# New order of products, halved gamma and diagonal turning in the head of an attention, layer norm and GRU kernel

### Which function is being tuned?

```python
def _L0_cond_ref(inputs, layer_idx, rms_weight, query_vectors, Wk, Wo, ln_gamma, ln_beta):
    ...
    block_repr = inputs.reshape(B, n_blocks, block_size, H).sum(axis=2)
    keys = jnp.einsum('bnh,kh->bnk', block_repr, Wk)
    rms = jnp.sqrt(jnp.mean(keys * keys, axis=-1, keepdims=True) + EPS)
    keys = keys / rms * rms_weight
    q = query_vectors[layer_idx]
    scores = jnp.einsum('bnh,h->bn', keys, q)
    attn = jax.nn.softmax(scores, axis=-1)
    attended = jnp.einsum('bn,bnh->bh', attn, block_repr)
    attended = jnp.broadcast_to(attended[:, None, :], (B, S, H))
    proj = jnp.einsum('bsh,kh->bsk', attended, Wo)
    x = inputs + proj
    mu = jnp.mean(x, axis=-1, keepdims=True)
    var = jnp.mean((x - mu) ** 2, axis=-1, keepdims=True)
    out = (x - mu) / jnp.sqrt(var + EPS) * ln_gamma + ln_beta
    return out
...
    def cell(h, x):
        gi = x @ W_ih + b_ih
        gh = h @ W_hh + b_hh
        i_r, i_z, i_n = jnp.split(gi, 3, axis=-1)
        h_r, h_z, h_n = jnp.split(gh, 3, axis=-1)
        r = jax.nn.sigmoid(i_r + h_r)
        z = jax.nn.sigmoid(i_z + h_z)
        n = jnp.tanh(i_n + r * h_n)
        h_new = (1.0 - z) * n + z * h
        return (h_new, h_new)
...
    x = x + _L0_cond_ref(x, 1, ...)
    x = x + _L1_cond_ref(cond_2048, x, ...)
    return x
```

### Which lines change?

The beta spread, the identity products of tiles 0 and 1, the score product and the warming products change places or go. Gamma's spread over the partitions and its copy are done in two halves of 256 columns. The loads of h0, b_ih and b_hh move from ScalarE's queue to SyncE's queue, behind w_ih. For tiles 0 and 1 the turned x1 is made in PSUM as a sum of two products, xb turned by the identity, and (x + proj - mean) * gamma turned by a diagonal matrix that holds 1/std; x1 itself is made on VectorE later, after tiles 2 and 3. The attention product for tiles 2 and 3 is split in two halves of columns: one after the turning of tiles 0 and 1, one inside products(0) behind its reset gate. VectorE's small initial copies come after the norming.

```diff
-WARM = (14, 2, 3, 9, 11, 7, 28)
+WARM = (14, 28)
...
+        row_scales = add[:, SLOTS - 2:SLOTS, 0:P]
...
-        y_banks = [p_rn[1], p_rn[2], p_z[4]]
-        turn_banks = [p_z[3], p_rn[1], p_z[3], p_rn[2]]
+        y_banks = [p_rn[1], p_rn[2]]
+        gamma_banks = [p_z[4], p_rn[0]]
+        turn_banks = [p_z[3], p_z[0], p_z[3], p_rn[2]]
...
                 for c in range(C):
                     sp.dma_start(wih_sb[:, c, :], w_ih[c * P:c * P + P, :]).then_inc(wih_in, 16)
+                sp.dma_start(h0_sb[:], h0).then_inc(bias_in, 16)
+                sp.dma_start(bih_sb[:], b_ih).then_inc(bias_in, 16)
+                sp.dma_start(bhh_sb[:], b_hh).then_inc(bias_in, 16)
                 for c in range(C):
...
-                act.dma_start(h0_sb[:], h0).then_inc(bias_in, 16)
-                act.dma_start(bih_sb[:], b_ih).then_inc(bias_in, 16)
-                act.dma_start(bhh_sb[:], b_hh).then_inc(bias_in, 16)
-
...
-                act.wait_ge(gamma_wide, 1)
-                act.copy(gamma_b[:], y_banks[2][:]).then_inc(norm_in, 16)
+                act.activation(root[:], eps_col[:], ACT.Sqrt)
+
+                def gamma_out(half):
+                    cols = slice(half * L, half * L + L)
+                    act.wait_ge(gamma_wide, half + 1)
+                    act.copy(gamma_b[:, cols], gamma_banks[half][:, cols]).then_inc(gamma_ready, 1)
...
-                def deviations(n):
-                    act.wait_ge(mv_ready, n + 2)
-                    act.activation(std[:, 0, n:n + 2], mv[:, n:n + 2, 1], ACT.Sqrt, bias=eps_col[:]
+                def deviations(n, tiles):
+                    act.wait_ge(mv_ready, n + tiles)
+                    act.activation(std[:, 0, n:n + tiles], mv[:, n:n + tiles, 1], ACT.Sqrt, bias=eps_col[:]
                                    ).then_inc(std_ready, 1)
 
-                deviations(0)
+                def scales(n):
+                    act.wait_ge(rstd_ready, n + 1)
+                    act.activation(row_scales[:, n, :], ident[:], ACT.Copy, scale=std[:, 1, n:n + 1]
+                                   ).then_inc(scales_ready, 1)
+
+                gamma_out(0)
+                deviations(0, 1)
+                gamma_out(1)
+                scales(0)
+                deviations(1, 1)
+                scales(1)
                 for n in range(N // SEGS):
                     x1_out(n)
-                deviations(2)
+                deviations(2, 2)
...
+                def summed(n):
+                    dve.wait_ge(proj_done, 4)
+                    dve.tensor_tensor(y[:, n, :], p_x[1][:], x_sb[:, n, :], ALU.add).then_inc(y_ready, 1)
+
+                def spread(m):
+
+                    if m < N // SEGS:
+                        dve.wait_ge(proj_done, m + 1)
+                    else:
+                        dve.wait_ge(y_ready, m - 1)
+                    dve.bn_stats(stats[:, m, :], y_of(m)).then_inc(stats_ready, 1)
+
+                def moments(m):
+                    dve.wait_ge(stats_ready, m + 1)
+                    dve.bn_aggr(mv[:, m, :], stats[:, m, :]).then_inc(mv_ready, 1)
+
+                def inverse(n, tiles, turn):
+                    dve.wait_ge(std_ready, turn)
+                    dve.reciprocal(std[:, 1, n:n + tiles], std[:, 0, n:n + tiles]).then_inc(rstd_ready, 1)
+
+                def centred(m):
+                    dve.wait_ge(gamma_ready, 2)
+                    dve.wait_ge(mv_ready, m + 1)
+                    dve.scalar_tensor_tensor(out=y[:, m, :], in0=y_of(m), scalar=mv[:, m, 0:1], in1=gamma_b[:],
+                                             op0=ALU.subtract, op1=ALU.mult).then_inc(xg_ready, 1)
+
+                def scaled(m):
+                    dve.wait_ge(rstd_ready, min(m, N // SEGS) + 1)
+                    dve.wait_ge(xg_ready, m + 1)
+                    dve.wait_ge(xb_ready, m + 1)
+                    dve.scalar_tensor_tensor(out=x1[:, m, :], in0=y[:, m, :], scalar=std[:, 1, m:m + 1],
+                                             in1=xb[:, m, :], op0=ALU.mult, op1=ALU.add).then_inc(x1_ready, 1)
+
+                spread(0)
+                moments(0)
+                spread(1)
+                inverse(0, 1, 1)
+                moments(1)
+                centred(0)
+                inverse(1, 1, 2)
+                centred(1)
+                summed(2)
+                summed(3)
+                spread(2)
+                spread(3)
+                moments(2)
+                moments(3)
+                inverse(2, 2, 3)
+                for m in range(N // SEGS, N):
+                    centred(m)
+                    scaled(m)
+                for m in range(N // SEGS):
+                    scaled(m)
+
                 dve.wait_ge(bias_in, 48)
...
-                def summed(n):
-                    dve.wait_ge(proj_done, 3)
-                    dve.tensor_tensor(y[:, n, :], p_x[1][:], x_sb[:, n, :], ALU.add).then_inc(y_ready, 1)
...
-                def normed(n):
-
-                    dve.wait_ge(std_ready, n // 2 + 1)
-                    dve.reciprocal(std[:, 1, n:n + 2], std[:, 0, n:n + 2]).then_inc(rstd_ready, 1)
-                    dve.wait_ge(norm_in, 48)
-                    dve.wait_ge(mv_ready, n + 2)
-                    for m in (n, n + 1):
-                        dve.scalar_tensor_tensor(out=y[:, m, :], in0=y_of(m), scalar=mv[:, m, 0:1],
-                                                 in1=gamma_b[:], op0=ALU.subtract, op1=ALU.mult).then_inc(xg_ready, 1)
-                        dve.wait_ge(rstd_ready, n // 2 + 1)
-                        dve.wait_ge(xg_ready, m + 1)
-                        dve.wait_ge(xb_ready, m + 1)
-                        dve.scalar_tensor_tensor(out=x1[:, m, :], in0=y[:, m, :], scalar=std[:, 1, m:m + 1],
-                                                 in1=xb[:, m, :], op0=ALU.mult, op1=ALU.add).then_inc(x1_ready, 1)
-
-                moments(0)
-                normed(0)
-                summed(2)
-                summed(3)
-                moments(2)
-                normed(2)
...
                     pe.wait_ge(x_in[n], 16)
                     last = pe.matmul(p_x[1][0:SUM_BLOCKS, :], sel[:, n, :], x_sb[:, n, :], start=(n == 0),
                                      stop=(n == N - 1))
+                    if n == 2:
+                        pe.wait_ge(id_made, 1)
+                        pe.matmul(y_banks[0][:], ident[:], x_sb[:, 0, :], start=True, stop=False)
                 last.then_inc(rows_done, 1)
-                pe.wait_ge(id_made, 1)
-                pe.matmul(y_banks[0][:], ident[:], x_sb[:, 0, :], start=True, stop=False)
+                pe.matmul(y_banks[1][:], ident[:], x_sb[:, 1, :], start=True, stop=False)
                 pe.wait_ge(rows_out, 1)
                 for c in range(C):
                     last = pe.transpose(p_x[0][:, c * SUM_BLOCKS:c * SUM_BLOCKS + SUM_BLOCKS], block_rows[:, c:D:C],
@@ -757,8 +791,6 @@
                 last.then_inc(br_done, 1)
                 pe.wait_ge(norm_in, 32)
                 pe.matmul(p_z[0][:], ones_row[:], norm_rows[:, 0, :], start=True, stop=True).then_inc(beta_wide, 1)
-                pe.matmul(y_banks[1][:], ident[:], x_sb[:, 1, :], start=True, stop=False)
-                warm(WARM[1])
                 pe.wait_ge(br_ready, 1)
                 pe.wait_ge(wk_in, 16)
                 for c in range(C):
@@ -768,7 +800,7 @@
 
                 pe.wait_ge(wo_in, 16)
                 for c in range(C):
-                    if c == C - 1:
+                    if c == C // 2:
                         pe.wait_ge(score_wide, 1)
                         pe.matmul(p_x[0][:, 64:64 + SUM_BLOCKS], score_b[:], ident[0:SUM_BLOCKS, 0:SUM_BLOCKS],
                                   start=True, stop=True).then_inc(score_out, 1)
@@ -777,20 +809,46 @@
                 last.then_inc(values_done, 1)
                 pe.wait_ge(exp_made, 1)
                 pe.transpose(p_x[0][0:SUM_BLOCKS, 128:128 + P], soft[:, 2, :], ident[:]).then_inc(exp_turned, 1)
-                pe.matmul(y_banks[2][:], ones_row[:], norm_rows[:, 1, :], start=True, stop=True
-                          ).then_inc(gamma_wide, 1)
+
+                def gamma_spread(half):
+                    cols = slice(half * L, half * L + L)
+                    pe.matmul(gamma_banks[half][:, cols], ones_row[:], norm_rows[:, 1, cols], start=True, stop=True
+                              ).then_inc(gamma_wide, 1)
+
+                gamma_spread(0)
                 pe.wait_ge(values_out, 1)
                 pe.wait_ge(exp_ready, 1)
                 for n in range(2):
                     pe.matmul(y_banks[n][:], exp_rows[:], values[:], start=False, stop=True).then_inc(proj_done, 1)
-                    warm(WARM[2 + n], p_z[0])
-                pe.wait_ge(key_sq, 1)
-                pe.wait_ge(key_dot, 1)
-                pe.matmul(p_x[1][:], exp_rows[:], values[:], start=True, stop=True).then_inc(proj_done, 1)
-                warm(WARM[4])
+                gamma_spread(1)
```

(62 more changed lines are left out.)

### What does the profiler show before the change?

One profiled execution on the slowest core, in us unless ns is written; L12 is line 12 of the kernel. 1 busy time (PEld: TensorE's weight loads), 2 busy tenths in 40 slices (PEclk: granted clock), 3 DMA queues, 4 the chain that ended last, 5 costly groups with the idle time before them and its releaser, 6 DMA issues.

```text
span 228.6 us, 4979 instructions; the slowest of 8 cores (227.4 to 228.6 us)
## 1 busy us (share of the span) xinstructions
PE 219.2 (96%) x1656; PEld 179.4 (79%) x1656; DVE 174.9 (77%) x389; ACT 162.7 (71%) x479; POOL 113.5 (50%) x164
## 2 busy tenths in 40 slices
PE   8699999999999999999999999889999999999992
PEld 3132688888888888888888888768888888888781
DVE  3054794158776899999999876678888888888886
ACT  2105346266857887877876787987899988989983
POOL 2000002122224355445444379797788878788972
PEclk9999999999999999999999999999999999999999
DMA  6999980000000000000000000000000000000013
GB/s 125 265 310 330 330 298 6 0 3 0 1 0 0 3 0 3 3 4 0 0 3 0 3 0 3 3 0 3 0 1 4 0 3 0 6 0 0 3 46 138
DMA packets 3084, 10.84 MB, mean 47 GB/s; under 512 B 738, under 2 KB 738, under 8 KB 2804
## 3 DMA queue, kind: packets, MB, share of 16 engines
q1 hardware_dynamic: 2592, 10.49, 14.3%
q10 hardware_dynamic: 468, 0.05, 0.2%
HBM read 9.49 MB, written 1.05 MB: 46 GB/s over the span
## 4 chain that ended last, share of the span: by engine, by line
PE 76%; POOL 4%; ACT 3%; DVE 2%; issue 2%; ACTq 0%; POOLq 0%; DVEq 0%
PE p_rn L897 25%; PE p_z L897 12%; PE p_rn L865 12%; PE p_z L865 6%; PE p_rn L855 3%; PE p_rn L857 3%; PE p_rn L884 3%; PE p_rn L886 3%; PE p_rn L877 2%; PE p_z L877 2%; PE p_z L855 1%; PE p_z L857 1%; POOL d L341 1%; POOL add L331 1%; POOL wih_sb L323 1%
## 5 line engine op out<-in xcount | busy, mean ns | idle before, releaser
L331 POOL TENSOR_TENSOR add<-wo_sb,x_sb 128x256 f32<-128x256 f32 x88 | 64.4, 734 | 53.8 <-ACT x_sb L467 40.2
L897 PE MATMUL p_rn<-d,whh 128*128 128x256 f16 x320 | 55.1, 273 | 1.0 <-POOL d L341 0.6
L897 PE MATMUL p_rn<-h,whh 128*128 128x256 f16 x256 | 43.9, 273 | 0.0
L897 PE MATMUL p_z<-d,whh 128*128 128x256 f16 x160 | 43.6, 272 | 0.0
L432 ACT ACTIVATE wk_sb<-p_rn 128x256 f32<-128x256 f32 x76 | 29.1, 383 | 14.3 <-PE p_rn L897 12.1
L467 ACT ACTIVATE x_sb<-p_rn 128x256 f32<-128x256 f32 x88 | 33.6, 382 | 4.3 <-DVE p_rn L662 2.3
L897 PEld LDWEIGHTS p_rn<-d,whh 128*128 128x128 f16 x320 | 30.8, 98 | 6.0 <-POOL d L341 2.0
L662 DVE TENSOR_TENSOR p_rn<-p_rn,gi 128x256 f32<-128x256 f32 x80 | 34.0, 425 | 1.8
L897 PE MATMUL p_z<-h,whh 128*128 128x256 f16 x128 | 34.9, 272 | 0.0
L689 DVE TENSOR_TENSOR_SCAN h_cur<-p_z,h_cur,add 128x256 f32<-128x256 f32 x40 | 29.6, 747 | 5.3 <-POOL add L331 5.2
L689 DVE TENSOR_TENSOR_SCAN h<-p_z,h,add 128x256 f16<-128x256 f32 x40 | 29.8, 746 | 3.4 <-POOL add L331 3.3
(11 more groups left out here) (167 smaller groups left out, 382.2 us busy)
## 6 DMA issues: line engine op xcount, KB each, us to landing
wih_sb<-w_ih SPq DMA_DIRECT2D x4, 768.0 KB, 16.9
whh_sb<-w_hh SPq DMA_DIRECT2D x4, 768.0 KB, 23.0
x_sb<-x SPq DMA_DIRECT2D x4, 256.0 KB, 4.6
wk_sb<-wkT SPq DMA_DIRECT2D x1, 1024.0 KB, 10.0
wo_sb<-woT SPq DMA_DIRECT2D x1, 1024.0 KB, 14.0
out<-xb SPq DMA_DIRECT2D x4, 256.0 KB, 2.1
q_b<-q ACTq DMA_DIRECT2D x1, 16.0 KB
rw_b<-rms_w ACTq DMA_DIRECT2D x1, 16.0 KB
```

What stands on the lines that cost most here:

```text
L331: pool.tensor_tensor(add[:, i % SLOTS, :], zc[:, i % SLOTS, :], nt[:, i % SLOTS, :], ALU.mult).then_inc(add_ready, 1)
L897: last = pe.matmul(places[g], whh16[:, h, columns(g)], states_of(i, h)[:, h, s], start=False, stop=(n == C - 1), skip_group_check=True)
```

### How fast was the old version?

| what | before |
|---|---|
| time, median of 3 runs (lowest to highest) | 230.09 us (230.04 to 230.49) |
| the profiled execution's own time | 230.63 us |
| its span, first to last instruction, slowest core | 228.6 us |
| PE busy | 219.2 us, 96% |
| DVE busy | 174.9 us, 77% |
| ACT busy | 162.7 us, 71% |
| POOL busy | 113.5 us, 50% |
| granted TensorE clock, slowest core | 1.000 |
| w_ih to SBUF, 4 transfers of 768 KB, issue to landing | 16.9 us median; issued from 3.56 us |
| warming products between the score and the first input product | 3 + 9 + 11 + 7 + 7 |
| bn_stats of a tile (L590) | 0.70 us |
| centring times gamma (L602), scaling plus xb (L607), each a tile | 0.75 us |
| gamma's copy out of PSUM (L391), x1T's copy (L395) | 0.59 us |
| turning one x1 tile on PE (L797, 4 instructions) | 0.66 us |

### Faster or slower?

Run time went up by 1.2%.

The changed kernel takes 233.19 us, the median of 4 runs (233.01 to 233.58), against 230.09 us before: a ratio over all runs of 1.0119, with a 95% interval of 1.009 to 1.0147. The two medians alone lie 3.1 us apart; against 20 later runs of the kernel before, with a median of 230.33 us (229.62 to 232.61), it is 2.9 us.

A forecast was written before the change was run, and what follows sets the result against it. The prediction took TensorE's chain to bound the kernel, so the start of products(1), the unbroken row's start, counts. Its sum was 230.1 + 0.85, about 230.95 us; it predicted 230.9 us, range 229.8 to 231.8.

The forecast's parts named there:

- The head gets faster: Path up to products(0): attention product near 22.0 us instead of 22.43, products(0) near 28.5 us, 2.1 us earlier.
- Tiles 2 and 3 now end last: Before products(1): x1 of tile 3 ready at 37.1 us, turned by 37.7, so products(1) starts 0.85 us later than 36.87.
- The clock stays at 1.000: TensorE's granted clock, 1.000 before: possible loss from removed warming products and new gaps was named, with no size in the sum.
- nothing behind takes the late start back: From products(1) on, the rest is TensorE's own row, so the 0.85 us later start stays in full.
- that remark: On TensorE's clock: the removed warming products and the new gaps could cost granted clock; no size given.
- The way to the other side: Strongest opposite case: tiles 2 and 3 not last, products(1) moves with products(0), 2.1 less 0.45 us kept: 228.45 us.

### Why was the prediction wrong?

**The main cause of the measured 3.1 us** is the place of the second half of the attention product for tiles 2 and 3, behind products(0)'s reset gate. It releases VectorE's norming of these tiles 2.1 us later (31.12 against 29.06 us), TensorE's fixed order has the turning of these tiles in front of products(1), so TensorE waits 1.38 and 0.85 us and starts products(1), the second item, 1.33 us later (38.20 against 36.87), and after these waits three cores run part of its first 16 passes at half clock, which costs another 1.55 us (5.01 against 3.46). With this half product put ahead of products(0), and all else of the change kept, the kernel took 229.14 us instead of 233.19 us, against 230.33 us for the kernel before beside it.

**The head gets faster, 2.1 us up to products(0), the first item: held, in part by luck.** On the slowest cores it was 1.9 us (30.62 to 28.68). The attention product was forecast near 22.0 and began at 22.00, though not quite by the forecast's way: the key products began at 13.26 and not at 12.75, and the value products did not wait for wo, which landed 11.8 us after its issue instead of 14.0, so that the keys and values followed each other directly. The forecast had taken wo's landing over from the slowest core of the trace before, where it was the latest of the eight (11.7 to 14.0 us), and in that trace it held the values up by 0.17 us only: their first weight load waited 0.51 us, and the loads behind it show 0.34 us each with nothing to wait for. The two misses cancelled by luck.

**Tiles 2 and 3 now end last, and products(1) starts 0.85 us later: held in mechanism, too small in size.** VectorE was forecast to start at 30.8 and did at 31.12; x1 of tile 3 was forecast for 37.1 and came at 37.37; its turning was forecast at 0.6 us with the latency and took 0.83; products(1) was forecast for 37.7 and began at 38.20, which is 1.33 us later than the 36.87 before (37.7 less 36.87 is 0.83, not the 0.85 of the sum, which changes nothing). With products of zeros in both waits, so that only this term was left, the kernel was 1.0 us slower than before by the medians and 1.2 us by the ratio.

**The clock stays at 1.000, so that nothing adds to the late start: this is the step that failed.** The sum had one term, 0.85 us. It named the removed warming products and the new gaps as a possible cost of granted clock, without a price or a place in the sum, which is a term put at nothing. That nothing behind takes the late start back did hold. The missing term was larger than the one in the sum: the 16 first passes of products(1) took 5.01 us, with a clock of 0.50 for about 3 us of them, where they took 3.46 us at 1.00: 1.55 us more on the slowest core, and 1.7 us more on two others. Products of zeros in the two waits alone brought the kernel from 233.19 to 231.36 us. The rows before gave a bound on it: 3.46 us of passes take at most 3.46 us more at half clock, and of 8 cores only one has to fall for the slowest to carry it; that the clock would be back after about 3 us they did not show. With both terms as measured afterwards the sum is 230.1 + 1.3 + 1.55 = 232.95 us, against 233.19 measured.

Nor was it the missing warming of the head that cost the clock, the other half of that remark. The clock stayed at 1.00 through the whole head of the changed kernel, and with the half product moved up it stayed there, and through products(1) too, without any zeros between the block sums and the final turnings. The remark had joined two causes, of which only the gaps were at work. Yet the zeros had been needed where the gaps were not filled: the kernel before without them took 232.74 us.

**The way to the other side, 228.45 us if the two tiles do not end last**, did not happen in the change as made. With the half product ahead of products(0) the kernel came near it, 229.14 us; there the second turning still waits 0.61 us for x1 of tile 3.

The Trainium skill bears on the failed step. Its page "Perfetto Trace Analysis", section Matmul Optimizations, says: "The matmul engine dynamically scales power based on utilization, so it's important that matmuls execute back-to-back in batches." The trace agrees on three of the cores, 0.50 after the waits against 1.00 with the waits filled. The Trainium skill's page "TensorE: Matmul & The Clock Gate", section HAM oscillation, describes a wait between bursts after which the next burst starts slow; here two waits of 1.38 and 0.85 us with a turning between them did it on three cores of eight and not on five.

### What carries over to other kernels?

Where an engine's order is fixed, reaching the first piece of bulk work earlier is worth nothing unless all that stands in front of the second piece comes earlier too: here 1.9 us gained up to products(0) became a loss behind it. Follow both chains to the start of the unbroken row, and don't put the product that releases the second chain inside the first piece to save its 0.45 us. Ask also whether what stands in front of the second piece is needed there: products(1) did not read the two tiles that TensorE waited for, and turning them behind it is the next thing to try. When a sum leaves TensorE a new wait, add a term for the passes behind it at half clock, on the slowest of all cores and not on the average one. Filler products of zeros paid where there was a gap: they were worth 1.5 to 1.8 us in the two new waits and 2.4 us in the head of the kernel before. That useful products with early inputs do the same service is suggested by the changed head, which kept a clock of 1.00 without zeros, and was not run alone.

### What did the hardware show that was not expected?

The same program with the same waits lost its clock on some cores and not on others: waits of 1.38 and 0.85 us were followed by about 3 us at 0.50 on cores 0, 3 and 6 and by none on the other five. In each other execution it was another set of cores. With 8 cores the slowest one carried it every time, so the runs look steady (233.01 to 233.58 us) though each single core is not. In this trace the three that fell are those that reached products(1) last (37.60, 37.61 and 38.20 us, the others at 37.36 or before), but with the whole attention product for these tiles moved into products(0) in the kernel before, the latest core (40.29 us) kept its clock and the earliest (39.17 us) lost it. Why a given core falls and its neighbour does not was not tried.

Three small loads of 14 KB together, moved from a queue beside that of the large ones to behind them, went with earlier landings: at the median of the eight cores wo landed 11.7 us after its issue instead of 12.8, and wk 8.6 instead of 9.3. The slowest cores alone, with 14.0 and 11.8 us for wo, would make this twice as large. The two variants that were made from the changed kernel have 11.8 us for wo, and the two made from the kernel before 12.5 and 12.9. The move was not undone alone, so that it is the reason is argued, not shown.
